# Gate products by channel halves and tile pairs, tile numbers by VectorE, row statistics by ScalarE, in a graph network with a mixture of experts

**Profile.** The page is one execution under the profiler, slowest core; times in us unless marked ns, Lnnn a source line. Parts: engine busy times, 40 slices in busy tenths (PEclk is TensorE's granted clock), DMA queues, the critical chain, the costliest instruction groups (busy, mean ns, idle before and its releaser), DMA issues.

```text
span 1590.0 us, 25733 instructions
## 1 busy us (share of the span) xinstructions
PE 1389.5 (87%) x9043; PEld 856.8 (54%) x9044; DVE 726.2 (46%) x1753; ACT 399.1 (25%) x1058; POOL 193.5 (12%) x169
## 2 busy tenths in 40 slices
PE   2565478898878999999999999999999973899996
PEld 2554344444434554447444474445544463899995
DVE  6989777777742332214112141312312337344442
ACT  1320344434430330103001040101201024243432
POOL 1000200000000000000000000000000013577774
PEclk9886789999998999999999999999999985899998
DMA  5244000000000000000000000000001147444443
GB/s 116 68 159 163 1 1 1 1 2 1 1 21 1 14 1 1 1 1 14 1 0 1 0 15 0 1 0 7 1 1 40 42 133 221 99 72 69 70 72 44
DMA packets 49740, 58.01 MB, mean 36 GB/s; under 512 B 14433, under 2 KB 41790, under 8 KB 49373
## 3 DMA queue, kind: packets, MB, share of 16 engines
q1 hardware_dynamic: 38876, 41.78, 8.9%
q0 software_dynamic: 10752, 14.74, 5.9%
HBM read 42.42 MB, written 14.09 MB: 36 GB/s over the span
## 4 chain that ended last, share of the span: by engine, by line
PE 79%; DVE 10%; ACT 4%; issue 3%; DVEq 1%; DMA 1%; SPq 0%; POOL 0%; POOLq 0%; ACTq 0%
PE bank L935 41%; PE bank L1025 9%; PE bank L1520 6%; PE bank L1530 6%; PE bank L841 4%; PE bank L2130 3%; ACT at L1996 3%; PE bank L2072 2%; DVE ohL L1794 1%; PE bank L941 1%; PE bank L2128 1%; PE bank L1465 1%; ACT m L862 1%; PE bank L1511 1%; DVE ohS L1903 1%
## 5 line engine op out<-in xcount | busy, mean ns | idle before, releaser
L935 PE MATMUL bank<-at,m 125*128 125x500 fp8e4 (+1 forms) x3500 | 689.7, 354 | 12.0 <-DVE aggT L949 6.1
L935 PEld LDWEIGHTS bank<-at,m 125*128 125x128 f16 x3500 | 318.0, 98 | 374.2 <-issue 56.7
L951 DVE SCALAR_TENSOR_TENSOR aggT<-bank,dnL,dinvB 128x500 f32<-128x500 f32 (+1 forms) x56 | 38.2, 682 | 453.8 <-PE bank L941 453.8
L1520 PEld LDWEIGHTS bank<-xtT,w1c 128*128 128x128 f32 x896 | 111.1, 196 | 3.3 <-ACT xtT L1281 0.5
L1520 PE MATMUL bank<-xtT,w1c 128*128 128x128 f32 x896 | 111.5, 279 | 0.1
L1530 PE MATMUL bank<-w2s,h1T 128*128 x448 | 106.1, 380 | 0.3 <-issue 0.3
L1248 POOL DMA_INDIRECT out_rows<-ytb,rowS x56 | 98.1, 1752 | 50.7 <-issue 18.8
L1217 POOL MEMSET xn<- 32x6450 f32 x1 | 5.5, 5468 | 792.6 <-PE bank L941 792.6
L1530 PEld LDWEIGHTS bank<-w2s,h1T 128*128 128x128 f32 x448 | 80.8, 190 | 9.5 <-issue 0.6
L1047 ACT ACTIVATE hB<-aggT,prm 128x500 f32<-128x500 f32 (+1 forms) x28 | 18.7, 667 | 266.7 <-DVE aggT L1091 266.7
L2130 PE MATMUL bank<-cnt,ohS 128*128 128x250 bf16 x504 | 75.8, 297 | 0.0
(11 more groups left out here) (387 smaller groups left out, 1608.9 us busy)
## 6 DMA issues: line engine op xcount, KB each, us to landing
slrow<-sl_dram SPq DMA_DIRECT2D x26, 512.0 KB, 4.8
w1s<-in_L_ffn_W SPq DMA_DIRECT2D x1, 4096.0 KB, 14.9
w2s<-in_L_ffn_W SPq DMA_DIRECT2D x1, 4096.0 KB, 15.5
xin<-in_x SPq DMA_DIRECT2D x1, 2800.0 KB
out_rows<-x SPq DMA_DIRECT2D x1, 2800.0 KB
x<-in_x SPq DMA_DIRECT2D x2, 1344.0 KB
xn_dram<-xn SPq DMA_DIRECT2D x1, 1677.0 KB, 7.6
dinvB<-dinv_dram SPq DMA_DIRECT2D x1, 1562.5 KB
```

The costliest lines, as they stand in the source:

```text
L935: pe.matmul(agg_bank(l, g)[:, 0:w], m[:, s, k, h * 128:(h + 1) * 128], at_block(q)[:, s, :], start=s == 0 and k == 0, stop=False)
L1520: last = pe.matmul(bank[4 + u][:, k * TT:(k + 1) * TT], w1c[:, u, h, k * 128:(k + 1) * 128], xtT[:, u, h, :], start=h == 0, stop=h == H - 1)
```

**Old kernel.**

| | us |
|---|---|
| median of 3 runs | 1595.48 |
| lowest and highest | 1593.04, 1597.01 |
| profiled execution, its own time | 1591.81 |
| its span in the trace | 1590.0 |
| PE busy | 1389.5 |
| DVE busy | 726.2 |
| ACT busy | 399.1 |
| POOL busy | 193.5 |

**Reference program.**

```python
# x: 3125 nodes x 256 channels; 53125 edges sorted by dst, 4 attributes each
x = x + gnn(layernorm(x), edges)     # 5 layers, 256 -> 256
x = x + ffn(layernorm(x))            # 8 experts, top 2, hidden 512

# one layer of gnn; norm = deg^-1/2[src] * deg^-1/2[dst]
msg = norm * (h[src] + edge_fea)
agg = segment_sum(msg, dst)
h = relu(concat([h, agg]) @ W + b)
h = (h - h.mean(0)) * rsqrt(h.var(0) + eps) * g + beta   # over nodes; relu too, but for the last layer

# ffn
logits = x @ Wg + bg + bias
w = softmax(top_k(logits, 2))
out = sum over the two experts of w * (relu(x @ W1[e] + b1[e]) @ W2[e] + b2[e])
```

**Patch.** There are five parts. ScalarE sums x and its squared deviations by two passes with an accumulated output, and VectorE turns the sums into scales at batches 3, 7 and 9 of the count. The weight scales of layers 0 to 4 are computed by VectorE ahead of the last two evictions of layer 0, and not ahead of all that are left. The gate products are done one channel half at a time for pairs of tiles; the first half's products go to their own bank, and eight of its thirteen pairs are turned around the statistics of the last half, ahead of its normalisation on ScalarE. They wait for the gate weights alone. The numbers `te` and `ts` are computed by VectorE, partly behind the index table, and no more by GpSimd. The pieces of the one-hot rows have other sizes. Allocations and semaphore counts that follow from this are left out.

```diff
@@ -42,7 +42,7 @@
 NHB = NCH // HB
-X_AT = 4
+X_AT = (3, 7, 9)
 EW_AT = 8
@@ -1072,7 +1074,13 @@
                         normalise(act, l, 0, b)
+            if l == L - 1:
+                for n in range(3):
+                    turned_act(act, n)
             root_act(act, l, 1)
+            if l == L - 1:
+                for n in range(3, EARLY_X):
+                    turned_act(act, n)
@@ -1163,16 +1171,34 @@
-        FW = 16 * (3 + 1 + NE)
-        R_PIECES = ((0, 7), (7, 13), (13, 19), (19, NT))
+        FW = 16 * (2 + 1 + NE)
+        R_PIECES = ((0, 8), (8, 15), (15, 21), (21, NT))
...
         EXP_AT = 10
-        GATE, IDS, USED = bank[4], bank[2], bank[3]
...
+        GATE, IDS, USED = (bank[4], bank[3]), bank[2], bank[3]
+        HALF = (NT + 1) // 2
+        EARLY_X = 8
+        def x_pair(n):
+            return range(n % HALF * 2, min(n % HALF * 2 + 2, NT))
+        def x_bank(n):
+            return bank[(2, 0, 1)[n % 3]]
+        def turned_x(n):
+            return xnT[:, n % 8, :]
+        def turned_act(act, n):
+            w = len(x_pair(n)) * P
+            act.wait_ge(s_gT, n + 1)
+            if n >= 8:
+                act.wait_ge(s_gl, n - 7)
+            act.activation(turned_x(n)[:, 0:w], x_bank(n)[:, 0:w], ACT.Copy).then_inc(s_gTe, 1)
@@ -1215,22 +1241,6 @@
             pool.memset(xn[96:TT, :, :], 0.0).then_inc(s_cst, 1)
-            pool.wait_ge(s_ends, 1)
-            done_at, before_at = cmpJ[:, 0, :, :], cmpJ[:, 1, :, :]
-            step(pool.tensor_tensor(done_at, nte[0:1, 2, :].unsqueeze(1).to_broadcast([1, J, NE]),
-                                    iotaJ[0:1, :].unsqueeze(2).to_broadcast([1, J, NE]), ALU.subtract))
-            step(pool.tensor_scalar(done_at, done_at, 0.5, None, ALU.is_lt))
...
-            pool.tensor_scalar(te[:, :], teF[:, :], float(NE - 1), None, ALU.min).then_inc(s_slot, 1)
             pool.wait_ge(s_xnd, 16 * len(X_STORES))
@@ -1252,6 +1262,7 @@
             pool.wait_ge(s_tab, 2)
+            pool.wait_ge(s_slot, 1)
             for j in range(J):
@@ -1261,11 +1272,12 @@
         def experts_act(act):
-            for t in range(NT):
-                act.wait_ge(s_gT, t + 1)
-                if t >= 2 * PER:
-                    act.wait_ge(s_gl, t - 2 * PER + 1)
-                act.activation(turned_x(t), bank[t % 4][:, 0:H * P].rearrange("p (h n) -> p h n", h=H), ACT.Copy).then_inc(s_gTe, 1)
+            for q in range(NQ):
+                normalise(act, L - 1, 1, q)
+                if 3 <= q < NQ - 1:
+                    turned_act(act, EARLY_X + q - 3)
+            for n in range(EARLY_X + NQ - 4, 2 * HALF):
+                turned_act(act, n)
             act.wait_ge(s_fve, 1)
@@ -1322,13 +1334,15 @@
-            dve.wait_ge(s_gate, 1)
-            step(dve.tensor_copy(csW[:, :], GATE[0:P, NT * NE:(NT + 1) * NE]))
+            dve.wait_ge(s_gl, HALF)
+            step(dve.tensor_copy(csW[:, :], GATE[0][0:P, NT * NE:(NT + 1) * NE]))
             step(dve.tensor_tensor(lga[:, :, :], by_node(fmv[:, :, 0]), by_expert(csW[:, :]), ALU.mult))
-            step(dve.tensor_tensor(lga[:, :, :], GATE[0:P, 0:NT * NE].rearrange("p (t e) -> p t e", e=NE), lga[:, :, :], ALU.subtract))
+            step(dve.tensor_tensor(lga[:, :, :], GATE[0][0:P, 0:NT * NE].rearrange("p (t e) -> p t e", e=NE), lga[:, :, :], ALU.subtract))
             dve.wait_ge(s_fsd, 1)
...
             dve.scalar_tensor_tensor(fnm[:, :], fmv[:, :, 0], -1.0, frs[:, :], ALU.mult, ALU.mult).then_inc(s_fnm, 1)
+            dve.wait_ge(s_gl, 2 * HALF)
+            step(dve.tensor_tensor(lga[:, :, :], lga[:, :, :], GATE[1][0:P, 0:NT * NE].rearrange("p (t e) -> p t e", e=NE), ALU.add))
             step(dve.tensor_tensor(lga[:, :, :], lga[:, :, :], by_node(frs[:, :]), ALU.mult))
@@ -1392,10 +1405,19 @@
                 dve.tensor_tensor(ohR[:, a:b, :, :], to_tiles(iotaT[:, :, :], b - a), by_pair(slp16[:, a:b, :], TT), ALU.is_equal).then_inc(s_R, 1)
+            step(dve.tensor_tensor(cmpJ[:, 0, :, :], nte[0:1, 2, :].unsqueeze(1).to_broadcast([1, J, NE]),
+                                   iotaJ[0:1, :].unsqueeze(2).to_broadcast([1, J, NE]), ALU.is_le))
+            step(dve.tensor_reduce(teF[:, :], cmpJ[:, 0, :, :], axis=XYZ, op=ALU.add))
             dve.wait_ge(s_idw, 1)
...
             step(dve.scalar_tensor_tensor(rowid[:, :], rowid[:, :], P / TT, IDS[:, J:2 * J], ALU.mult, ALU.add))
+            step(dve.tensor_tensor(cmpJ[:, 0, :, :], cmpJ[:, 0, :, :], nte[0:1, 1, :].unsqueeze(1).to_broadcast([1, J, NE]), ALU.mult))
+            step(dve.tensor_reduce(tsF[:, :], cmpJ[:, 0, :, :], axis=XYZ, op=ALU.add))
+            step(dve.scalar_tensor_tensor(tsJ[:, :], teF[:, :], NE - 0.5, iotaJ[0:1, :], ALU.is_gt, ALU.mult))
+            step(dve.tensor_tensor(tsF[:, :], tsF[:, :], tsJ[:, :], ALU.max))
+            step(dve.tensor_scalar(ts[:, :], tsF[:, :], 1.0, None, ALU.add))
+            dve.tensor_scalar(te[:, :], teF[:, :], float(NE - 1), None, ALU.min).then_inc(s_slot, 1)
             dve.wait_ge(s_idw, 2)
@@ -1451,39 +1473,59 @@
-            def turn_x(t):
-                pe.wait_ge(s_lo, NT * (L + 1) + set_of(t // PER * PER).stop)
-                if t >= 4:
-                    pe.wait_ge(s_gTe, t - 3)
-                for h in range(H):
-                    last = pe.transpose(bank[t % 4][:, h * P:(h + 1) * P], x2[:, t, h * 128:(h + 1) * 128], ident[0:P, 0:P])
+            def turn_x(n):
+                j, tiles = n // HALF, x_pair(n)
+                if n < 3:
+                    if n:
+                        pe.wait_ge(s_add, H * NQ * (L - 1) - 2 + n)
+                else:
+                    pe.wait_ge(s_gTe, n - 2)
+                pe.wait_ge(s_lo, NT * L if j == 0 and n else NT * (L + j) + set_of(tiles[0] // PER * PER).stop)
+                for i, t in enumerate(tiles):
+                    last = pe.transpose(x_bank(n)[:, i * P:(i + 1) * P], x2[:, t, j * 128:(j + 1) * 128], ident[0:P, 0:P])
                 last.then_inc(s_gT, 1)
...
-            def gate(t):
-                pe.wait_ge(s_gTe, t + 1)
-                for h in range(H):
-                    last = pe.matmul(GATE[0:P, t * NE:(t + 1) * NE], turned_x(t)[:, h, :], wgs[:, h, :], start=h == 0, stop=h == H - 1)
+            def gate(n):
+                j = n // HALF
+                pe.wait_ge(s_gTe, n + 1)
+                for i, t in enumerate(x_pair(n)):
+                    last = pe.matmul(GATE[j][0:P, t * NE:(t + 1) * NE], turned_x(n)[:, i * P:(i + 1) * P], wgs[:, j, :], start=True, stop=True)
                 last.then_inc(s_gl, 1)
...
-            pe.wait_ge(s_fw, FW)
+            def back(s):
+                for t in range(PER * s, set_of(PER * s).stop):
+                    row_pe(pe, 1, t)
+            pe.wait_ge(s_lo, NT * (L + 1))
+            for n in range(3):
+                turn_x(n)
+            pe.wait_ge(s_wg, 16)
             pe.wait_ge(s_agge, H * NQ * L)
             for h in range(H):
-                pe.matmul(GATE[0:P, NT * NE:(NT + 1) * NE], ones[:, 0:P], wgs[:, h, :], start=h == 0, stop=h == H - 1)
-            for t in range(3 * PER):
-                row_pe(pe, 1, t)
-            for s in range(SETS_T):
-                tiles = range(PER * s, set_of(PER * s).stop)
-                if s:
-                    for t in range(PER * (s - 1), PER * s):
-                        gate(t)
-                for t in tiles:
-                    turn_x(t)
-                for t in range(PER * (s + 3), min(PER * (s + 4), NT)):
-                    row_pe(pe, 1, t)
-            for t in range(PER * (SETS_T - 1), NT):
-                gate(t)
+                pe.matmul(GATE[0][0:P, NT * NE:(NT + 1) * NE], ones[:, 0:P], wgs[:, h, :], start=h == 0, stop=h == H - 1)
+            for n in range(3, EARLY_X):
+                gate(n - 3)
+                turn_x(n)
+            for n in range(EARLY_X - 3, EARLY_X):
+                gate(n)
+            for s in range(3):
+                back(s)
+            for n in range(EARLY_X, EARLY_X + 3):
+                turn_x(n)
+                back(n - EARLY_X + 3)
+            for n in range(EARLY_X, EARLY_X + 2):
+                gate(n)
+                turn_x(n + 3)
+            back(SETS_T - 1)
+            for n in range(EARLY_X + 2, HALF):
+                gate(n)
+            for n in range(HALF, 2 * HALF):
+                turn_x(n)
+                if n >= HALF + 2:
+                    gate(n - 2)
+            for n in range(2 * HALF - 2, 2 * HALF):
+                last = gate(n)
             pe.sem_inc(s_apart, 1)
-            pe.matmul(GATE[0:1, NT * NE + NE:NT * NE + NE + 1], ones[0:1, 0:1], ones[0:1, 0:1], start=True, stop=True).then_inc(s_gate, 1)
             pe.wait_ge(s_msk, 1)
@@ -1556,7 +1598,7 @@
                 sp.dma_start(xin[lo:hi, :, :], node_rows(x, lo, hi)).then_inc(s_x, 16)
-            sp.dma_start(wgs[:, :, :], wg.rearrange("(h p) e -> p h e", p=128)).then_inc(s_fw, 16)
```

(71 more changed lines are left out.)

**After the run.** Faster: a run takes 1.5% less time than it did.

The changed kernel took 1571.15 us in the median of four runs (1569.09 to 1572.46), the kernel before 1595.31 us beside it. The ratio is 0.9848, with a 95% interval of 0.9831 to 0.9865, so 24 us or 1.5% are gained.

A forecast was written before the change was run, and what follows sets the result against it. The span was taken as a serial chain in which savings at three places reach the end: 6 us (statistics of x) + 4 (weight scales) + about 10 (gate) = 20 us, from 1595.5 to 1575 us, between 1565 and 1585.

The forecast's parts named there:

- the statistics of x: Row statistics ahead of the count's batches: of 10 us leaving VectorE about 6 us are saved.
- the weight scales: Layer 0, about 474.7 to 478.85 us: VectorE's scales moved behind run beside the last two groups, 4 us saved.
- the order of the gate: Gate: first half's turns and products fill TensorE's idle stretch, 6 us, plus 1.5 us of VectorE work leaving the chain.
- the tile numbers: End of the gate chain: VectorE's small operations, slowed while GpSimd computes the tile numbers, give 2 us.
- the whole 8.4 us that TensorE stood still: Gate: TensorE does next to nothing for 8.4 us, waiting for parameters that it doesn't need yet.
- the delay that the forecast had: Gate: ScalarE's copies delay the last normalisation by about 2 us, counted against the gain.
- a wait of 3 to 5 us at batch 7 of the count: Count of layer 0's start: ScalarE's second pass can start only near batch 3, so batch 7 waits 3 to 5 us.

**Why the total came out and the parts didn't.**

The forecast was 1575 us, from 6 us for the statistics of x, 4 for the weight scales, 7.5 for the order of the gate, and 2 for the tile numbers. The kernel took 1571.15 us, within the range. That the total came so near is partly luck: the gate gave about twice its term, the statistics of x about half, and the tile numbers nothing, so that the misses cancelled in part.

**The main cause is the gate section.** With it alone put back, and all other parts of the change kept, the kernel took 1583.12 us at a ratio of 0.9938 to the kernel before, against 0.9848 for the whole change: 14.4 of the 24 us, or 12.0 by the medians. From the scales of the last channel half to the first top-8 operation TensorE, ScalarE and VectorE took 36.6 us before and 21.9 after, 14.7 us less; the forecast had 7.5. One trace of each kernel splits the 14.7 into three:

- The wait for parameters that aren't needed. When TensorE alone no longer waited for the experts' biases, the stretch fell to 32.1 us, 4.5 less in the trace; the time of that kernel, at a ratio of 0.9988 (0.9968 to 1.0008), is too uncertain to show it. The wait could give no more, as TensorE then waited 3.7 us for the first normalised block. The forecast had put the whole 8.4 us that TensorE stood still down to the parameters.
- The order by halves and pairs, with three pairs ahead of the normalisation: 28.5 us, 3.6 less.
- Five more pairs ahead: 21.9 us, 6.6 less. A pair costs TensorE 0.61 us at the high clock, so five are 3 us, and 2 of these go again, as ScalarE's copies delay the last normalisation: the row transposes began 3.3 us after the scales and not 1.2, which is the delay that the forecast had. The rest, some 5.6 us, is put down to the clock: with three pairs ahead 15.0 us had a granted clock of 0.50 and 3.9 us one of 0.60, in the changed kernel it was 6.5 us at 0.50. By the time, the kernel with three pairs ahead was only 2.4 us slower than the changed one (1573.53 against 1571.15 us), so the 6.6 us need not be the usual difference.

**The size of the gate's term is the step that missed, and much of the miss is the clock.** The forecast said that how it is granted to the new order isn't known, and took 6 us for the order and 1.5 for VectorE. Before, TensorE had a granted clock of 0.50, which is 1.2 GHz, for 5.9 us of its work and again 0.51 for 12.2 us in this section; after, it was at 0.50 for 6.5 us, and the 12.9 us that followed were at 1.00, or 2.4 GHz. Before, TensorE did 98 matmuls in 10.5 us at 0.98 and 59 in 12.2 us at 0.51, which is 9.3 and 4.8 a microsecond, so 11.6 us less at the low clock are worth an estimated 5.6 us. For the second fall it isn't that TensorE rested less: in all seven other traces (of the kernel before and of the six experiments) the clock rose and then fell again after 6.8 to 10.2 us of nearly uninterrupted work, ahead of the last gate products. In the changed kernel even the first fall, at 1288.1 us, came while TensorE was at its gate products, with no rest of over 0.3 us in the 5 us before it. Its gate products were simply finished, at 1306.6 us, before the second fall at 1308.6. With three pairs early it fell at 1295.0 us, and 15 us of products ran at the low clock. The changed kernel is near this edge: with the statistics of x back on VectorE the fall came at 1302.8 us, ahead of the last products, and the stretch took 22.7 us and not 21.9, although the first low stretch was shorter there (3.4 us). Which property of the work makes the clock fall is open. The Trainium skill says in "TensorE: Matmul & The Clock Gate", section "What's actually happening", that the clock follows how busy TensorE has been, and that it rises with activity. The traces agree with the rise, which came after 6.4 us of work at the low clock in the kernel before and after 6.8 us in the changed one; the second fall came on an engine that the profile shows as busy throughout.

**The weight scales gave their own time, and in the traces the products behind the wait as well.** The forecast saw VectorE's 4.2 us of scales in front of an eviction and took 4 us. With the scales alone moved, in the kernel before, the time was 1588.4 us, 3.2 us less by the ratio (0.6 to 5.6) and 6.1 by the medians. In the trace TensorE's wait fell from 6.3 to 2.1 us, and the group of 50 products behind it from 12.90 to 10.74 us. The mechanism was right; by the trace the term left out what the shorter wait did to the clock of the work behind it, while the time by the ratio leaves the forecast's 4 us standing.

**The statistics of x were worth less.** The forecast had 10 us leave VectorE, a wait of 3 to 5 us at batch 7 of the count for ScalarE's second pass, and 6 us gained. The wait was longer, and there was a second one, for the first pass, at batch 3. VectorE in the changed kernel:

```profile
45.57 0.18 DVE L1815 TENSOR_SCALAR xneg<-xsum 125x25 f32<-125x25 f32 x1 [1.82 <-ACT xjunk L1986]
60.76 0.18 DVE L1818 TENSOR_SCALAR xve<-xsq 125x25 f32<-125x25 f32 x1 [5.62 <-ACT xjunk L1993]
```

So 7.4 of the 10 us came back as waiting. The passes themselves were no dearer than reckoned (10.09 and 12.15 us, where 12.4 each was taken). The step that failed is the start of ScalarE's work: x had landed only at 35.42 us, ScalarE's first pass ended at 45.5, and the four evictions of edge attributes (3.05 us) came ahead of the second, which began at 48.58 and ended at 60.73. The roots of the degrees came 3.3 us earlier, not 6, and 2.7 us of these were left at the last conversion of the adjacency matrix. With the statistics alone moved, in the kernel before, the ratio was 0.998 (0.9969 to 0.9991), 3.2 us.

**The tile numbers gave nothing.** The forecast took 2 us, as VectorE's small operations were slowed while GpSimd computed. The timelines of VectorE, before:

```profile
1338.44 0.83 DVE L1367 TENSOR_SCALAR nte<-nte 125x8 f32<-125x8 f32 x1
...
1342.43 1.00 DVE L1380 TENSOR_SCALAR sltile<-sltile 125x50 f32<-125x50 f32 x1
1343.47 0.59 DVE L1381 CAST slt<-sltile 125x50 int16<-125x50 f32 x1
```

and after:

```profile
1318.55 0.17 DVE L1380 TENSOR_SCALAR nte<-nte 125x8 f32<-125x8 f32 x1
...
1321.74 0.19 DVE L1393 TENSOR_SCALAR sltile<-sltile 125x50 f32<-125x50 f32 x1
1321.97 0.19 DVE L1394 CAST slt<-sltile 125x50 int16<-125x50 f32 x1
```

The slowing is gone, and the time that it cost was as forecast: from the first top-8 operation to the finished index table it took 26.2 us and takes 24.3. The Trainium skill, in "SBUF — State Buffer", section "SBUF: two separate sides", describes a port pair that VectorE and GpSimd share: an operation of GpSimd, or one of VectorE that reads two inputs from SBUF or runs in a mode that uses both ports, holds it, if it starts first, for the whole instruction while the other is blocked. The 0.83 us that became 0.17 agree with it; which of these operations use the pair isn't shown by the traces. But the 1.9 us were lost again at once, as the first gather took longer to land. The chains, before:

```profile
1355.93 5.58 DMA xtb<-xn_dram,rowG
```

and after:

```profile
1334.07 7.51 DMA xtb<-xn_dram,rowG
```

From the first top-8 operation to the first expert product it is 34.3 us in both, and 34.1 to 34.8 in all eight traces, whichever engine computed the tile numbers. The DMA stretches in the first 2 us of the gathers, before and after:

```profile
1356.00:1358.00 2.00, 0.00 (x0) 0.00 (x0) 0.90 (x4) 0.00 (x0) 1.70 (x2) 0.96 0.80 174
```

```profile
1334.00:1336.00 2.00, 0.00 (x0) 0.00 (x0) 1.79 (x8) 0.00 (x0) 1.63 (x2) 0.97 1.03 312
```

After the change the gathers find the DMA engines full, at 312 GB/s. The store of x to the output, issued over 10 us up to 1331.9, is the transfer that is under way; its start hangs on ScalarE's normalisation of the rows, which the change didn't shorten. The records of the DMA queues fit this: the last packet of the stores ended at 1360.8 us before and the gather landed at 1361.5, after the change it was 1340.9 and 1341.6, and with the gate alone put back 1353.1 and 1353.8. In all eight traces the stores ended 32.1 to 32.8 us after the first top-8 operation and the gather landed some 0.7 us later. That the gather waits for the store is argued from these rows and wasn't tried. VectorE also works more beside the first gather when it computes the tile numbers (8 operations against 4 in the stretches above), and no run parts the two.

By the marks of the traces the parts are 2.7 us (x), 7.7 (scales), 14.7 (gate) and 0 (tile numbers), 25.1 in all, and the measured difference is 24.2. By the ratios of the runs they are 3.2, 3.2 and 14.4, or 20.8 in all, with an uncertainty of some us; how much above its own 4 us the move of the scales is worth stays open.

**What to carry to other kernels.**

Where a serial stretch has TensorE at half its clock for most of its time, look at the granted clock in 2 us steps, and count what still has to be done when it falls. The order of the work can be worth more than the work that is moved: here five pairs, 3 us of products, shortened the stretch by 6.6 us in one trace of each kernel. An operation that another engine's wait ends on can be worth more than its own length, by what the wait does to the clock of the products behind it. Before work is moved to make an index table sooner, look at what the DMA engines carry when its gather is issued.

**What the runs showed of the hardware.**

- The clock of TensorE fell to 0.50 in the midst of nearly uninterrupted work, 6.8 to 10.2 us after it had risen, in all traces whose gate products lasted that long: at 1313.4 us before, 1311.1 with the wait alone taken away, 1295.0 with three pairs early. TensorE did fp32 transposes and products with 8 columns there. In the changed kernel it stayed high for 13.7 us, the last 2 of these without work.
- A pass of ScalarE with an accumulated output is two instructions a tile, and each copy with its read of 0.19 us took 0.40 us in step (10.09 us for 25 tiles of 125x256), the squares with a bias 0.49 (12.15 us). The same tiles without a sum, with scale and bias, took 0.50 in the kernel before (12.40 us), where the output was fp32 and not bf16. A pass with an accumulated output took no longer than that one.
- Kernels that are alike up to 460 us differ there by 3 us from one execution to another: of four with the statistics of x on VectorE the last conversion was once at 459.9 and three times at 462.4 to 463.1. A single trace of before isn't enough to price a part of 3 us there.
